# Attention block: the parts of T split in order of need, the key bias added with the second product, other banks for T in image 0

## The edit

- In image b > 0, DVE writes the rest of A11 before the rests of S1, and all the rests of S1 to S4 after all the direct blocks and all the sums. ScalarE writes the high parts in the same order. The counts in the waits follow.
- In image 0 the rests of A22 and A11 come ahead of every sum, ScalarE copies A21 after the high parts of A22 and A11, and DVE splits the combined parts of h before the key dot product instead of after it.
- ScalarE copies the first product out without the bias, as soon as the bias row has left its staging rows; DVE adds the bias together with the second product, one instruction for one, and forms the bias (`key_bias`) after all the rests.
- In image 0 the T units 0 to 7 use the banks 1, 2, 3, 4, 0, 5, 6, 7 instead of 1, 2, 3, 4, 5, 6, 7, 0. Bank 0 is the first that the product A11 writes: it then holds unit 4, which the sums S2 and S3 read, and no longer unit 7, which the last sum reads.

```diff
--- before.py
+++ after.py
@@ -36,6 +36,7 @@
 P_A11, P_A12, P_S1, P_S2, P_S3, P_A22, P_S4 = range(7)
 
 T_SUM = {S1: (1, 2), S2: (3, 5), S3: (4, 6), S4: (7, 8)}
+T_SPLIT = {A22: 0, A11: 2, A12: 4, S1: 6, S2: 8, S3: 10, S4: 12}
 
 BQ, BK, BV, GW, GB, BO = (CT * i for i in range(6))
 
@@ -128,7 +129,7 @@
             return t[:, at:at + count, :]
 
         def t_bank(b, j):
-            return (j + 1) % 8 if b == 0 else j
+            return (1, 2, 3, 4, 0, 5, 6, 7)[j] if b == 0 else j
 
         u_bank = [4, 5, 6, 0]
 
@@ -311,12 +312,10 @@
                     pe.wait_ge(s_scaled, (b - 1) * 8 + j + 1)
                 elif j < 3:
                     pe.wait_ge(s_prod_lo[0], CT)
-                elif j < 6:
-                    pe.wait_ge(s_prod_lo[1], j - 2)
-                elif j == 6:
+                elif j < 7:
+                    pe.wait_ge(s_prod_lo[1], (1, CT, 2, 3)[j - 3])
+                else:
                     pe.wait_ge(s_vec_sb, 3)
-                else:
-                    pe.wait_ge(s_prod_lo[1], CT)
 
             def t_bank_read(b, bank):
 
@@ -348,7 +347,7 @@
                     for i in range(CT):
                         cs = slice(i * P, (i + 1) * P)
                         if i == 0:
-                            pe.wait_ge(s_tlo, b * 14 + 2 * a + 2)
+                            pe.wait_ge(s_tlo, b * 14 + T_SPLIT[a] + 2)
                             if name[0] == "t":
                                 pe.wait_ge(s_hplo, b * 4 + int(name[1]))
                         if p in (P_A11, P_A12):
@@ -497,8 +496,15 @@
                 act.wait_ge(s_tsum, b * 8 + T_SUM[a][kk])
                 nc.scalar.activation(t_part(r_hi, a, kk), stage[:, t_full[a] + kk, :], ACT.Copy).then_inc(s_thi, 1)
 
+            def copy_first(b, i):
+
+                act.wait_ge(s_bias_out, (b + 1) * DMA)
+                act.wait_ge(s_unit, b * UNITS + S0 + 4 * P_A11 + i + 1)
+                nc.scalar.activation(stage[:, i, :], ring[:, i, :], ACT.Identity).then_inc(s_p1, 1)
+
             def copy_scores(b, p, i, m, to, done):
 
+                act.wait_ge(s_kb, b + 1)
                 act.wait_ge(s_unit, b * UNITS + S0 + 4 * p + i + 1)
                 nc.scalar.activation(stage[:, to, :], ring[:, i, :], ACT.Identity,
                                      bias=keybias[:, m:m + 1]).then_inc(done, 1)
@@ -528,24 +534,22 @@
                 nc.scalar.activation(v_part(r_hi, m), ring[:, m, :], ACT.Identity).then_inc(s_vhi, 1)
 
             for b in range(B):
-                copy_a21(b, 0)
-                copy_a21(b, 1)
+                if b > 0:
+                    for kk in range(2):
+                        copy_a21(b, kk)
+                for a in (A22, A11):
+                    for kk in range(2):
+                        t_direct_part(b, a, kk)
+                if b == 0:
+                    for kk in range(2):
+                        copy_a21(b, kk)
                 for kk in range(2):
-                    t_direct_part(b, A22, kk)
-                for kk in range(2):
-                    t_sum_part(b, S1, kk)
-                for kk in range(2):
-                    t_direct_part(b, A11, kk)
-                for a in (S2, S3):
+                    t_direct_part(b, A12, kk)
+                for a in (S1, S2, S3, S4):
                     for kk in range(2):
                         t_sum_part(b, a, kk)
-                for kk in range(2):
-                    t_direct_part(b, A12, kk)
-                for kk in range(2):
-                    t_sum_part(b, S4, kk)
-                act.wait_ge(s_kb, b + 1)
                 for i in range(CT):
-                    copy_scores(b, P_A11, i, i, i, s_p1)
+                    copy_first(b, i)
                 for k in range(CT):
                     shift_input(b, k)
 
@@ -768,6 +772,8 @@
                 a.then_inc(s_dot, 1)
 
             def key_bias(n):
+                if n == 0:
+                    dve.wait_ge(s_bqk, 1)
                 dve.wait_ge(s_bias_in, (n + 1) * DMA)
                 nc.vector.tensor_scalar(keybias[:, :], key_raw[:, :], bqk[:, :], None, ALU.add).then_inc(s_kb, 1)
 
@@ -806,19 +812,18 @@
             for i in range(CT):
                 product_rest(1, i, u_lo, u_hi, ring[:, u_bank[i], :])
             h_combined(0)
+            for c in range(CT):
+                h_combined_rest(0, c)
             dve.wait_ge(s_vec_sb, 2)
             for k in range(CT):
                 key_dot(0, k)
             dve.wait_ge(s_vec, 3)
             nc.vector.tensor_tensor(out_bias[:, :], ps_ob, col[:, BO:BO + CT], ALU.add).then_inc(s_vec_sb, 1)
-            for c in range(CT):
-                h_combined_rest(0, c)
-            dve.wait_ge(s_bqk, 1)
 
             def t_direct_rest(b, a, kk):
                 j = {A22: 2, A11: 4, A12: 6}[a] + kk
                 i = T_ORDER[j][0]
-                dve.wait_ge(s_thi, b * 14 + 2 * a + kk + 1)
+                dve.wait_ge(s_thi, b * 14 + T_SPLIT[a] + kk + 1)
                 nc.vector.scalar_tensor_tensor(t_part(r_lo, a, kk), ring[:, t_bank(b, j), :], t_bias[:, i:i + 1],
                                                t_part(r_hi, a, kk).bitcast(FP32), ALU.add,
                                                ALU.subtract).then_inc(s_tlo, 1)
@@ -841,9 +846,18 @@
                                                ALU.add if a in (S1, S4) else ALU.subtract).then_inc(s_tsum, 1)
 
             def t_sum_rest(b, a, kk):
-                dve.wait_ge(s_thi, b * 14 + 2 * a + kk + 1)
+                dve.wait_ge(s_thi, b * 14 + T_SPLIT[a] + kk + 1)
                 nc.vector.tensor_tensor(t_part(r_lo, a, kk), stage[:, t_full[a] + kk, :],
                                         t_part(r_hi, a, kk).bitcast(FP32), ALU.subtract).then_inc(s_tlo, 1)
+
+            def add_first(b, i):
+
+                if i == 0:
+                    dve.wait_ge(s_kb, b + 1)
+                dve.wait_ge(s_p1, b * 4 + i + 1)
+                dve.wait_ge(s_unit, b * UNITS + S0 + 4 * P_A12 + i + 1)
+                nc.vector.scalar_tensor_tensor(stage[:, i, :], ring[:, CT + i, :], keybias[:, i:i + 1], stage[:, i, :],
+                                               ALU.add, ALU.add).then_inc(s_c11, 1)
 
             def add_scores(b, p, i, to, copied, done):
 
@@ -934,29 +948,31 @@
             for b in range(B):
                 more = b + 1 < B
 
+                if b == 0:
+                    for a in (A22, A11):
+                        for kk in range(2):
+                            t_direct_rest(b, a, kk)
                 for kk in range(2):
-                    t_direct_rest(b, A22, kk)
+                    if b > 0:
+                        t_direct_rest(b, A22, kk)
                     t_sum(b, S1, kk)
                 if b > 0:
                     scale_output(b - 1, 1, 3)
                 for kk in range(2):
-                    t_sum_rest(b, S1, kk)
-                for kk in range(2):
-                    t_direct_rest(b, A11, kk)
+                    if b > 0:
+                        t_direct_rest(b, A11, kk)
                     t_sum(b, S2, kk)
                     t_sum(b, S3, kk)
-                for a in (S2, S3):
-                    for kk in range(2):
-                        t_sum_rest(b, a, kk)
-                key_bias(b)
                 for kk in range(2):
                     t_direct_rest(b, A12, kk)
                     t_sum(b, S4, kk)
-                for kk in range(2):
-                    t_sum_rest(b, S4, kk)
-
+                for a in (S1, S2, S3, S4):
+                    for kk in range(2):
+                        t_sum_rest(b, a, kk)
+
+                key_bias(b)
                 for i in range(CT):
-                    add_scores(b, P_A12, i, i, s_p1, s_c11)
+                    add_first(b, i)
                     if i > 0:
                         max_step(b, 0, i, i, s_c11, b * 4 + i + 1)
                 if more:
```

More of the change, by code:

```diff
@@ L942, in _ @@
                 for kk in range(2):
-                    t_sum_rest(b, S1, kk)
-                for kk in range(2):
-                    t_direct_rest(b, A11, kk)
+                    if b > 0:
+                        t_direct_rest(b, A11, kk)
                     t_sum(b, S2, kk)
                     t_sum(b, S3, kk)
-                for a in (S2, S3):
+                for kk in range(2):
+                    t_direct_rest(b, A12, kk)
+                    t_sum(b, S4, kk)
+                for a in (S1, S2, S3, S4):
                     for kk in range(2):
@@ L951, in _ @@
                 key_bias(b)
-                for kk in range(2):
-                    t_direct_rest(b, A12, kk)
-                    t_sum(b, S4, kk)
-                for kk in range(2):
-                    t_sum_rest(b, S4, kk)
                 for i in range(CT):
-                    add_scores(b, P_A12, i, i, s_p1, s_c11)
+                    add_first(b, i)
                     if i > 0:
```

## The computation

```python
# x: (16, 512, 32, 32), N = 1024 positions, per image:
h = group_norm(x, gn_w, gn_b)                     # 32 groups
q, k, v = split(qkv_w @ h + qkv_b)                # 512 channels each
attn = softmax(q.T @ k / sqrt(512), axis=-1)      # 1024 x 1024
out = x + out_w @ (attn @ v) + out_b
```

## The kernel as it stood

| what | value |
|---|---|
| time, median of 3 runs | 2090.51 us (2089.49 to 2090.78) |
| profiled execution | 2092.37 us, span 2090.6 us |
| granted TensorE clock, mean | 0.996 |
| PE (TensorE matmul) | 2045.6 us busy, 98%, 8956 matmuls |
| DVE | 1612.7 us busy, 77% |
| ACT (ScalarE) | 949.6 us busy, 45% |
| POOL (GpSimd) | 410.0 us busy, 20% |

### Its profile

One profiled execution on the slowest core, in us unless ns is written; L12 is line 12 of the kernel. 1 busy time (PEld: TensorE's weight loads), 2 busy tenths in 40 slices (PEclk: granted clock), 3 DMA queues, 4 the chain that ended last, 5 costly groups with the idle time before them and its releaser, 6 DMA issues.

```text
span 2090.6 us, 23149 instructions
## 1 busy us (share of the span) xinstructions
PE 2045.6 (98%) x8956; PEld 1677.4 (80%) x8956; DVE 1612.7 (77%) x1949; ACT 949.6 (45%) x1179; POOL 410.0 (20%) x237
## 2 busy tenths in 40 slices
PE   8799999999999999999999999999999999999998
PEld 6587888878878888887878878788787888878787
DVE  7678678786877878778796787868768787787865
ACT  6444444543445444454444445434454444444451
POOL 1113021130302213021130211303022030211302
PEclk9899999999999999999999999999999999999999
DMA  5203213041230503214032230412305032140313
GB/s 168 82 1 51 82 31 102 1 82 51 37 97 7 125 2 51 82 21 112 1 51 82 31 102 1 81 52 37 96 6 122 6 51 82 21 112 1 51 41 51
DMA packets 88269, 118.37 MB, mean 57 GB/s; under 512 B 47824, under 2 KB 48432, under 8 KB 88160
## 3 DMA queue, kind: packets, MB, share of 16 engines
q1 hardware_dynamic: 68864, 80.98, 12.2%
q0 software_dynamic: 19296, 35.92, 12.1%
HBM read 46.78 MB, written 67.74 MB: 55 GB/s over the span
## 4 chain that ended last, share of the span: by engine, by line
DVE 42%; PE 28%; issue 8%; ACT 7%; DMA 7%; POOL 5%; DVEq 0%; POOLq 0%; SPq 0%
PE ring L262 9%; PE ring L263 9%; PE ring L264 9%; DVE stage L871 5%; DVE r_lo L876 4%; POOL stage L629 4%; DVE stage L839 4%; ACT stage L516 4%; DVE r_lo L822 3%; DVE stage L887 3%; DVE stage L766 3%; DMA inv<-inv_row 3%; DVE r_lo L845 2%; DVE r_lo L881 2%; ACT r_hi L523 2%
## 5 line engine op out<-in xcount | busy, mean ns | idle before, releaser
L262 PE MATMUL ring<-r_hi 128*128 128x512 f32 x1568 | 611.6, 390 | 8.1 <-DVE r_lo L684 8.1
L263 PE MATMUL ring<-r_lo,r_hi 128*128 128x512 f32 x1568 | 611.0, 390 | 0.0
L264 PE MATMUL ring<-r_hi,r_lo 128*128 128x512 f32 x1568 | 610.8, 390 | 0.0
L262 PEld LDWEIGHTS ring<-r_hi 128*128 128x128 f32 x1568 | 294.9, 188 | 69.9 <-DVE r_lo L684 8.9
L264 PEld LDWEIGHTS ring<-r_hi,r_lo 128*128 128x128 f32 x1568 | 294.9, 188 | 61.6
L263 PEld LDWEIGHTS ring<-r_lo,r_hi 128*128 128x128 f32 x1568 | 294.9, 188 | 61.1
L516 ACT ACTIVATE stage<-stage 128x1024 f32<-128x1024 f32 x128 | 135.7, 1060 | 449.8 <-DVE stage L871 448.0
L503 ACT ACTIVATE stage<-ring,keybias 128x512 f32<-128x512 f32 x256 | 171.3, 688 | 202.9 <-PE ring L264 202.9
L637 POOL PARTITION_ALL_REDUCE all_max<-run_max x32 | 57.2, 1787 | 891.1 <-DVE run_max L864 615.9
L262 PE MATMUL ring<-h_hi,g_hi 128*128 128x512 f32 x512 | 201.3, 393 | 2.0 <-DVE run_max L908 1.2
L263 PE MATMUL ring<-h_lo,g_hi 128*128 128x512 f32 x512 | 199.4, 389 | 0.0
(11 more groups left out here) (100 smaller groups left out, 3064.5 us busy)
## 6 DMA issues: line engine op xcount, KB each, us to landing
xs<-x_in SPq DMA_DIRECT2D x64, 512.0 KB, 6.0
out<-xs SPq DMA_DIRECT2D x64, 512.0 KB, 3.2
out<-run_max POOLq DMA_DIRECT2D x86, 256.0 KB, 4.3
out<-spare POOLq DMA_DIRECT2D x42, 256.0 KB, 4.3
inv<-inv_row SPq DMA_DIRECT2D x32, 256.0 KB, 3.9
stage<-stage POOLq DMA_DIRECT2D x3, 512.0 KB, 8.4
stage<-wk SPq DMA_DIRECT2D x4, 256.0 KB, 3.8
stage<-wq SPq DMA_DIRECT2D x4, 256.0 KB, 5.0
```

The lines of the kernel that those rows point to most:

```text
L262: nc.tensor.matmul(ps_out, st_hi, m_hi, start=first, stop=False, skip_group_check=goes_on)
L263: nc.tensor.matmul(ps_out, st_hi, m_lo, start=False, stop=False, skip_group_check=goes_on)
L264: return nc.tensor.matmul(ps_out, st_lo, m_hi, start=False, stop=last, skip_group_check=goes_on)
```

## Expected

PE, busy 98% of the span, was taken to bound the kernel, so only its gaps could give time. Image 0's likeliest 12 us plus 21 us in images 1 to 15 made 33 of 2090.5 us: 2057.5 us, range 2050 to 2071.

## Timing with the edit

The kernel now needs 1.6% less time.

The changed kernel takes 2056.55 us (median of 4 runs, 2053.04 to 2058.72), the kernel before 2090.65 us in the same comparison. The ratio is 0.9835, 95% interval 0.9818 to 0.9852: 1.65% faster. The forecast was 2057.5 us.

What follows compares the result with a forecast made beforehand.

Steps and rivals of the forecast that it cites:

- 12.7 us from the wait: Image 0, PE's 14.7 us wait before the first product: about 2 us stay, so 12.7 us go.
- the reduction: Image 0: if GpSimd's reduction holds up DVE's rests and sums as it did the splits of h, 4 us are lost.
- 1 us from the clock: Image 0, after PE's wait: about 1 us more gained because the clock, at half by then, need not climb back.
- 1.4 us each, 21 us: Images 1 to 15, first and second products: 1.1 and 0.3 us gained, 1.4 us per image, 21 us in 15 images.
- The first term: Images 1 to 15, first product: the 0.8 us wait, PE's start and the slower first matmul give about 1.1 us each.
- The second: Images 1 to 15, second product: start 0.47 us after the previous matmul instead of 0.23, slower first matmul; 0.3 us each.
- No new wait at the third product: Third product: rests of S1 to S4 done by about 209.3 us, first added tile needed only near 211.4 us.
- The strongest way to the other side: Third product: DVE, eight rests behind, is late by some 2 us in each image; the time is 2096 us.
- The price of 2096 us: Time if DVE is late for the third product: all 21 us and part of image 0's gain or more taken back.

## Afterwards

### Why the prediction was right, and where some of its terms were not

**The main cause.** The kernel is 34 us faster because PE, the engine of the matmuls, no longer stands waiting for VectorE (DVE) ahead of the first and the second score product. DVE's work was not made less: it is busy for 1612.0 us, against 1612.7 before. About 22 us come from images 1 to 15, where DVE writes the rest (the low part) of A11, the block of T that the first product needs, ahead of the rests of the sum S1 and leaves all rests of the sums S1 to S4 for later. With this part alone (the order of the rests, and the key bias formed behind them) put into the kernel before, the time was 2068.67 us against 2090.92; with the order of the rests alone taken out of the changed kernel it was 2075.17 us against 2056.55. The other 12 us come from image 0, where the first product starts 24.78 us after the first of the T units (the products that form T) instead of 37.61; the part ahead of that unit took 0.5 us longer.

**What bounds the kernel.** The forecast took the matmuls as the limit and counted only their pauses. This was right: the stretches before and within the first two products account for 35.0 of the 35.1 us between the spans, and from the third product to the next image both kernels take 92.48 us.

**Image 0: 12.7 us from the wait.** The forecast counted DVE's steps at 0.66 us from the end of the key dot product at 54.6 us to the fourth sum at 60.0 us, and left 2 us of the wait. Measured: dot product done at 54.9 us, first product at 60.50 us, wait 1.9 us, 12.8 us gone. It takes banks and order together. With the old banks in the changed kernel the stretch from the first T unit to the first product was 29.11 us, with the new banks alone in the kernel before 31.02 us, and with both 24.78 us. The banks choose which sum the first product waits for, and the order decides when that sum and A11's rest are written.

**Image 0: the reduction.** The forecast took 1.7 us off this image's 13.7 us (12.7 and 1), as GpSimd's reduction over the partitions might hold up the rests and sums. That doubt did not come true: beside the reduction (55.23 to 61.4 us) four rests took 2.72 us and six sums 4.04 us, 0.66 us apiece as elsewhere. The reduction does hold up the splits of h, DVE's instructions that write the rests of h's combined parts. They took 4.63 us with the dot product behind them and 8.96 us with it ahead, and putting it ahead again in the changed kernel moved the first product to 64.67 us. In that run one of the four splits took 5.55 us and the others 1.21 us, so one instruction stood while the reduction ran. The splits read both inputs from SBUF, the rests and sums read one from PSUM. The Trainium skill, page "SBUF — State Buffer", section "SBUF: two separate sides", says that a DVE instruction with two SBUF inputs and a GpSimd instruction that reads SBUF lock each other out. The trace agrees with that rule on both kinds, with 8.96 against 4.63 us and with 0.66 us apiece. Size alone is not the reason: in the changed kernel a subtraction of only 128 x 4 elements from SBUF (`h_bias`) takes 0.16 us, and up to 2.28 us where it lies beside one of GpSimd's reductions. From image 1 on a split still meets the reduction in the changed kernel (at 171.95 us two of them took 6.45 us). What this costs PE is at most its short pauses before the last T units, some 5 us in 15 images; no run moves these splits.

**Image 0: 1 us from the clock.** This term failed. The forecast held that with a pause of only 2 us the clock would have little to climb back from, worth about 1 us. But the clock fell behind this pause as well: from 61.45 us on the matmuls started 0.43 us apart, the granted clock was 0.50 between 62 and 64 us (the lower level, 1.2 GHz), and the first two products took 12.62 us against 12.65 before. The term measured 0.03 us.

**Images 1 to 15: 1.4 us each, 21 us.** The forecast had 1.1 us at the first product (the wait, PE's start after it and a slow first matmul) and 0.3 us at the second. Measured in 15 images were 14.67 us ahead of the first product and 7.98 us from the first product to the third, 1.51 us an image and 22.7 us in all. The first term was right: 0.96 us of pause and 0.14 us of the slow first matmul. The second was sized too small: 0.25 us of pause and 0.14 us of its slow first matmul make 0.39 us. The rest, 0.02 us an image, lies in PE's short pauses before the last T units. Of the pause at the second product 0.13 us fits the forming of the key bias, which lay ahead of A12's rest and now lies behind all rests: with the old order of rests but the bias formed behind them, the two products took 11.29 us, against 11.42 before. No run moved the bias alone.

**No new wait at the third product.** The strongest way to the other side was that DVE, with eight rests to write first, would be late with the first added tiles by 2 us an image. In image 1 the rests end at 196.4 us, the first tile is added near 197.4 us, and the third product starts at 198.89 us: 1.5 us to spare. Even with the bias added in ScalarE's copy of the first product, which then stands 3.62 us for it, the tile came near 198.8 us for a product at 199.63 us, and the time was 2056.60 us. So joining the bias to the second product has no part in the gain; it only leaves more room. The price of 2096 us that this way was given does not follow from its 2 us: 16 images make 32 us, and 2057.5 and 32 us are 2089.5 us, about the time before.

**Luck in the total.** The forecast of 2057.5 us lies 1 us from the measured 2056.55 us, closer than its terms. It claimed 1 us from the clock that did not come, took 1.7 us off for a delay that did not come either, had 1.7 us too little in images 1 to 15 (22.7 against 21 us), and image 0's first T unit came 0.5 us later, which it had not counted. The profiles differ by 35.1 us and not 33; the medians are 34.1 us apart, and the runs of the changed kernel alone lie between 2053.04 and 2058.72 us.

### What to carry to other kernels

Where the limiting engine waits only briefly and at a fixed place, list what its next instruction needs and what the feeding engine writes ahead of it that is needed later. Moving two instructions of 1.28 us together back removed a pause of 0.96 us in each image here, and the 0.14 us by which the first matmul behind it was slow. A wait at a buffer's reuse has two handles, which buffer is reused first and when its readers run; here the banks alone gave 6.6 us, the order alone 8.5 us and both together 12.8 us. And compare a small change by the stretch it acts on: in two executions whose code for images 1 to 15 is the same, the T units of these images took 328.8 and 332.4 us, 3.6 us apart through pauses that the change does not touch.

### What the runs showed of the hardware that was not expected

What a pause of PE costs in clock does not follow from its length alone. It does not grow with the pause, and one near 2 us can cost as much as one of 15 us, or nothing. The granted clock in image 0 of the kernel after, by stretches (length, then busy time and instructions of PE, PEld, DVE, ACT, POOL, then clock, DMA share, GB/s):

```profile
58.00:60.00 2.00, 0.65 (x3) 0.19 (x1) 2.00 (x4) 1.32 (x3) 2.00 (x1) 1.00 0.00 0
60.00:62.00 2.00, 1.50 (x5) 1.25 (x6) 2.00 (x4) 1.88 (x4) 1.36 (x1) 0.76 0.03 8
62.00:64.00 2.00, 2.00 (x6) 1.54 (x5) 2.00 (x4) 1.35 (x3) 0.00 (x0) 0.50 0.10 3
64.00:66.00 2.00, 2.00 (x9) 1.63 (x8) 2.00 (x4) 1.60 (x3) 0.00 (x0) 0.88 0.19 5
```

The clock fell after the matmuls had started again: the first three were 0.31 and 0.24 us apart, the next ones 0.40 and then 0.43. The time of the first two products in image 0, which is 10.88 us at full clock, by the pause ahead of them (the distance between the two starts less the usual 0.23 us; the idle time that the profile gives is some 0.15 us less):

| pause, us | first two products, us | first product starts, us | half clock, us | kernel |
|---|---|---|---|---|
| 2.0 | 12.62 | 60.5 | 61.1 to 64.5 | changed |
| 2.5 | 11.00 | 63.8 | 55.5 to 58.9 | changed, banks of before |
| 7.0 | 13.77 | 64.7 | 60.4 to 70.6 | changed, dot product ahead of the splits |
| 8.3 | 13.03 | 65.8 | 60.0 to 70.2 | before, new banks |
| 14.9 | 12.65 | 72.8 | 62.7 to 76.3 | before |

The products lose about half of the time that they spend at half clock. After the pause of 7.0 us this was 5.9 us, after that of 14.9 us it was 3.5 us. In the first case the clock had fallen 4 us before the products began, in the second 10 us. In images 1 to 15 of the kernel before, pauses of 0.96 us on average left the matmuls 0.23 us apart. So of these pauses the one of 2.0 us cost 1.7 us more than itself, and the one of 0.96 us about 0.1.

The same pause of 2.0 us ahead of the first product brought the clock down in three profiles (the changed kernel, with the old order of rests, and with the bias in ScalarE's copy), and one of 2.1 us ahead of a T unit in the kernel with the banks of before. In this last kernel the pause of 2.5 us ahead of the first product, 4.9 us after the clock had come back, did not. Every profile also has a pause of 1.0 to 2.4 us near 26 us, while the products of the weights are formed. The clock fell behind it in two of the eight (pauses of 2.0 and 2.4 us) and not in the other six, the changed kernel among them with 2.3 us. What decides whether a pause near 2 us brings the clock down is open.
